# Values times W2 ahead of attention, and the second normalisation inside it

**Trace summary.** The page is one execution under the profiler, slowest core; times in us unless marked ns, Lnnn a source line. Parts: engine busy times, 40 slices in busy tenths (PEclk is TensorE's granted clock), DMA queues, the critical chain, the costliest instruction groups (busy, mean ns, idle before and its releaser), DMA issues.

```text
span 2165.4 us, 24672 instructions
## 1 busy us (share of the span) xinstructions
PE 2113.1 (98%) x9736; PEld 970.2 (45%) x9736; DVE 1314.9 (61%) x1588; ACT 633.5 (29%) x784; POOL 147.7 (7%) x107
## 2 busy tenths in 40 slices
PE   8987999999999999999999999999799999999998
PEld 4444444444444444444444444444344444444443
DVE  4877766556556556656655655655478655555553
ACT  4868433322322333332242333233122100000000
POOL 0332000000000000000000000001365000000000
PEclk9998999999999999999999999999999999999999
DMA  6856463453453354354345345335899999999994
GB/s 225 303 215 243 115 162 88 115 147 87 107 148 94 96 133 120 87 123 138 87 112 150 87 106 144 98 93 117 236 283 219 256 255 266 263 263 267 265 267 123
DMA packets 531050, 362.87 MB, mean 168 GB/s; under 512 B 470337, under 2 KB 470337, under 8 KB 522305
## 3 DMA queue, kind: packets, MB, share of 16 engines
q1 hardware_dynamic: 531008, 362.33, 60.7%
HBM read 209.20 MB, written 35.65 MB: 113 GB/s over the span
## 4 chain that ended last, share of the span: by engine, by line
PE 63%; issue 24%; DVE 5%; DMA 3%; ACT 2%; POOL 1%; SPq 1%; POOLq 0%; ACTq 0%; DVEq 0%
PE ps L726 28%; PE ps L706 28%; PE ps L745 5%; POOL work_region L553 1%; PE ps L599 1%; DMA work_region<-in_L_gnn_value_dram 1%; DMA work_region<-work_region 1%; PE ps L606 1%; DVE work_region L1217 1%; DVE key_region L1197 1%; DVE rmax L1219 1%; SPq L443 1%; DMA work_region<-o_scr 1%; DVE value_region L1202 1%; DVE work_region L1252 0%
## 5 line engine op out<-in xcount | busy, mean ns | idle before, releaser
L726 PE MATMUL ps<-key_region,work_region 128*128 128x512 f16 x3072 | 671.5, 380 | 4.3 <-DVE work_region L1252 3.6
L706 PE MATMUL ps<-value_region,work_region 128*128 128x512 f16 x3072 | 670.0, 380 | 2.3 <-DVE work_region L1282 2.3
L726 PEld LDWEIGHTS ps<-key_region,work_region 128*128 128x128 f16 x3072 | 301.0, 98 | 367.7 <-DVE work_region L1252 4.6
L706 PEld LDWEIGHTS ps<-value_region,work_region 128*128 128x128 f16 x3072 | 300.9, 98 | 366.3 <-DVE work_region L1282 2.8
L789 PE MATMUL ps<-key_region,value_region 128*128 128x512 f16 x2048 | 442.2, 379 | 0.0
L956 ACT ACTIVATE work_region<-work_region 128x1024 f32<-128x1024 f32 x128 | 135.2, 1057 | 651.9 <-DVE work_region L1252 647.0
L1223 DVE TENSOR_TENSOR work_region<-work_region 128x1024 f16<-128x1024 f32 x128 | 156.8, 1225 | 254.5 <-ACT work_region L976 254.5
L789 PEld LDWEIGHTS ps<-key_region,value_region 128*128 128x128 bf16 x2048 | 200.4, 98 | 241.6
L1252 DVE SCALAR_TENSOR_TENSOR work_region<-ps,r_s,work_region 128x512 f32<-128x512 f32 x256 | 190.8, 748 | 179.3 <-PE ps L726 178.7
L964 ACT ACTIVATE work_region<-work_region,nbias,sc 128x1024 f32<-128x1024 f32 x128 | 158.5, 1238 | 129.5 <-DVE nbias L1272 128.9
L1217 DVE TENSOR_TENSOR work_region<-work_region 128x1024 f32<-128x1024 f32 x128 | 157.8, 1233 | 4.4
(11 more groups left out here) (124 smaller groups left out, 976.7 us busy)
## 6 DMA issues: line engine op xcount, KB each, us to landing
work_region<-in_adj_dram SPq DMA_DIRECT2D x64, 2048.0 KB, 8.4
work_region<-in_L_gnn_value_dram SPq DMA_DIRECT2D x16, 1024.0 KB, 7.8
work_region<-in_x_dram SPq DMA_DIRECT2D x11, 1024.0 KB, 7.8
value_region<-in_L_gnn_key_dram SPq DMA_DIRECT2D x8, 1024.0 KB, 9.8
q_scr<-work_region SPq DMA_DIRECT2D x8, 1024.0 KB, 5.4
work_region<-q_scr SPq DMA_DIRECT2D x32, 256.0 KB, 8.1
o_scr<-work_region SPq DMA_DIRECT2D x32, 256.0 KB, 8.3
work_region<-o_scr SPq DMA_DIRECT2D x8, 1024.0 KB, 5.9
```

The lines of the kernel that those rows point to most:

```text
L706: last = pe.matmul(bank(6), pT[m][:, lh * (SC // P) + k, :], VV[:, (SC // P) * m + k, rh, :], start=(m == 0 and k == 0 and i == 0), stop=( ...
L726: last = pe.matmul(bank(n % 4), qT[s[1]][:, lh, a, :], KT[:, rh, a, n * D:(n + 1) * D], start=(i == 0), stop=(i == 3 * DB - 1))
```

**Old kernel.**

- Time, median of 3: 2169.69 us
- Profiled execution: its own time, span: 2167.19 us, 2165.4 us
- PE busy: 2113.1 us (98%), 9736 matmuls
- DVE busy: 1314.9 us (61%)
- ACT busy: 633.5 us (29%)
- POOL busy: 147.7 us (7%)
- DMA: 362.87 MB, mean 168 GB/s
- Granted TensorE clock, mean: 0.989

**Task.**

```python
h = relu(layernorm(x))
q = h @ Wq.T + bq;  k = key @ Wk.T + bk;  v = value @ Wv.T + bv
scores = (q @ k.T) / sqrt(N) * adj
prob = softmax(where(abs(scores) < 1e-5, -1e9, scores))
x1 = x + (prob @ v) @ Wm.T + bm
h2 = relu(layernorm(x1))
out = x1 + adj @ (h2 @ weight) + bias
```

**Patch.**

- Values are scaled and split by groups (`split_upper`, `split_lower`), turned by DMA and multiplied with W2 on TensorE: 14 tiles of values among the scores of tile 0, 18 among those of tile 1. The results are split into VV.
- The context of a tile, out of bank 6 or 7 in turn, times the inverse of the sum and added to x + bias, is x1 at once. Statistics, normalisation, split, turning and a store of the turned h2 follow per tile, inside the attention step of two tiles later. o_scr and the projection stage are gone; only the support products stay behind attention.
- Exponentials are written in place over the scores, and the adjacency rows of tile t+2 are loaded after p_lo instead of exp_made.
- W2 and W1 are split in the query stage (groups 3 and 4), not behind it. Values are bounded by a root of a sum of squares instead of a largest magnitude.
- Loops of the query stage are unrolled. In the convolution GpSimd adds the last bias, and the misses are summed ahead of the last two outputs.

```diff
@@ TensorE: tile 0, tile 1, the context and the support
+            def value_tile(v):
+                g = v // GT
+                pe.wait_ge(value_turned[TURNED_TO[g]], value_turnings(g))
...
+                for lh, rh in ((0, 0), (0, 1), (1, 0)):
+                    for a in range(DB):
+                        last = pe.matmul(value_bank(v), value_T[TURNED_TO[g]][:, lh, v % GT, a, :], w2hl[:, a, rh, :],
+                                         start=(n == 0), stop=(n == 3 * DB - 1))
+                        n += 1
+                last.then_inc(value_product, 1)
...
+            def first_step():
+                for n in range(CH):
+                    later = range(GT * (n + 2), min(GT * (n + 3), NT))
+                    for t in later[:2]:
+                        turn_key(t)
+                    pe.wait_ge(key_hi, GT * (n + 1))
+                    pe.wait_ge(key_lo, GT * (n + 1))
+                    score_chunk((0, 0), n, n >= 4)
+                    for t in later[2:]:
+                        turn_key(t)
+                    for v in early_values(n):
+                        value_tile(v)
...
+                    if not c:
+                        first_step()
+                    else:
+                        for n in range(CH):
+                            score_chunk(s, n, True)
+                            if isinstance(t, int) and t == 1:
+                                for v in late_values(n):
+                                    value_tile(v)
                 if c:
                     t = idx(c)
-                    wait_from(pe, context_made, t)
+                    if not isinstance(t, int) or t >= 2:
+                        pe.wait_ge(x1_made, t - 1)
...
-            project(0)
-            project(1)
-            pe.wait_ge(w1_back, 16)
-            pe.wait_ge(context_made, NT)
-            for g in range(NG):
-                if g + 2 < NG:
-                    project(g + 2)
+            support(0)
+            pe.wait_ge(x1_made, NT)
+            for g in range(1, NG):
                 support(g)
@@ VectorE: the residual and the second normalisation of one tile
+            def first_x1(c):
+                t = idx(c)
+                dve.wait_ge(context_quarter, HC * t + HC)
+                dve.wait_ge(xb_made, t + 1)
+                dve.scalar_tensor_tensor(X, bank(6 + c[1]), linv[:, 2:3], X, ALU.mult, ALU.add).then_inc(x1_made, 1)
+                dve.wait_ge(x1_made, t + 1)
+                norm.rebase(NORM_MARKS * t)
+                norm.mark(dve.bn_stats(stats[:, 0, :], X))
+                norm.settle()
+                dve.memset(linv[:, 3:4], 0.0)
+                norm.mark(dve.bn_aggr(mv[:, 0, :], stats[:, 0, :]))
+                norm.settle()
+                dve.tensor_scalar(mv[:, 0, 1:2], mv[:, 0, 1:2], EPS, None, ALU.add).then_inc(var4_made, 1)
+
+            def normalise2(u):
...
+                dve.wait_ge(x1_stored, 16 * u + 16)
+                dve.tensor_scalar(X, X, mv[:, 0, 0:1], rs[:, 0:1], ALU.subtract, ALU.mult).then_inc(xn4_made, 1)
@@ SyncE: the order of a tile's transfers
+            for t in range(2, NT):
+                store_x1(t - 2)
+                load_x(t - 1)
+                turn_h2(t - 2)
+                turn_probs(t, 0)
+                store_h2(t - 2)
+                for m in range(1, HC):
+                    turn_probs(t, m)
+                if t + 2 < NT:
+                    attention_loads(t + 2)
```

More of the change, by code:

```diff
@@ L43 @@
 SC = N // HC
+EARLY = 14
 KB = 1024
@@ L116, in program @@
         key32 = view(VR, 0, 64, F32).rearrange("p (t d) -> p t d", d=D)
[L117 to L119 removed]
+        xg = [rows32(R, 8 * n) for n in range(2)]
         hT = [view(r, kb, 8, F16).rearrange("p (h a n) -> p h a n", h=2, a=DB) for r, kb in ((KR, 0), (R, 16))]
@@ L258, in idx, with value_bank, early_values, late_values @@
             return 2 * tile[0] + tile[1]
-        def value_home(g):
-            return 1 + (g - 1) % 3 if g else 0
         def key_bank(t):
[L265 to L277, removed]
+            return bank(t if t < 2 * GT else GT + t % 2)
+        def value_bank(v):
+            return bank(GT + v % GT if v >= EARLY else GT + 2 + v % 2)
+        def early_values(n):
+            return range(2 * n - 2, 2 * n) if n else ()
+        def late_values(n):
+            return range(EARLY + 3 * n, EARLY + 3 * n + 3) if n < 6 else ()
+        SPLIT_AFTER = {(0, 0): 1, (0, 2): 2, (0, 4): 3, (0, 6): 4, (1, 0): 5, (1, 1): 6, (1, 2): 7}
+        HOME = (0, 1, 0, 1, 2, 3, 2, 3)
+        TURNED_TO = (0, 1, 0, 2, 0, 2, 0, 2)
+        def home_loads(g):
+            return 16 * HOME[:g + 1].count(HOME[g])
+        def value_turnings(g):
+            return 16 * TURNED_TO[:g + 1].count(TURNED_TO[g])
+        def wait_split_free(eng, g):
+            if g == 0:
+                eng.wait_ge(q_product, DB * NG)
+            elif g == 1:
+                eng.wait_ge(q_stored[1], 16 * NG // 2)
+            elif g == 5:
+                eng.wait_ge(keyT_made, NT)
+            else:
+                before = 4 if g == 6 else g - 1
+                eng.wait_ge(value_turned[TURNED_TO[before]], value_turnings(before))
         def turned_count(t, m):
@@ L294, in attention_steps, with group @@
             step(None, (last, 1))
[L296 to L312, removed]
+        def group(k):
+            return divmod(k, 2) if 0 <= k < NG else None
         @block.sync
@@ L355, in _ @@
-            group_loads(NG - 1, 1)
-            store_queries(NG - 4, 0)
-            store_queries(NG - 3, 1)
-            def load_values(g):
-                sp.dma_start(value_homes[value_home(g)], group_rows(value, g)).then_inc(value_loaded[value_home(g)], 16)
+                sp.dma_start(q_scr[k * GT:(k + 1) * GT].rearrange("s p m -> p s m"),
+                             qst[k % 2].rearrange("p s h a n -> p s (h a n)")).then_inc(q_stored[k % 2], 16)
+            for k in range(NG):
+                group_loads(k)
+                if k == 1:
+                    sp.wait_ge(weight_product, 2 * DB + 2)
+                    sp.dma_start(w1_s, w1.rearrange("(a p) d -> p a d", p=P)).then_inc(w1_in, 16)
+                if k >= 3:
+                    store_queries(k - 3)
@@ L455, in _ @@
-            load_context(0)
+            store_queries(NG - 2)
+            sp.wait_ge(q_stored[0], 16 * NG // 2)
+            for t in range(2):
+                load_query(t)
+            sp.wait_ge(q_product, DB * NG)
+            load_values(1)
+            store_queries(NG - 1)
+            turn_values(0)
+            load_values(2)
+            turn_values(1)
+            load_values(3)
+            sp.wait_ge(value_product, GT)
+            turn_values(2)
+            sp.wait_ge(keyT_made, GT * 7)
@@ new lines, in _ @@
+            load_values(4)
+            turn_values(3)
+            sp.wait_ge(value_product, 2 * GT)
+            split_done(3)
+            sp.dma_start(tt[1], adj[rows(1), :]).then_inc(adj_in[1], 16)
+            sp.wait_ge(keyT_made, NT)
+            load_values(5)
+            sp.wait_ge(value_product, 3 * GT)
+            turn_values(4)
+            load_values(6)
+            sp.wait_ge(value_product, 4 * GT)
+            turn_values(5)
+            load_values(7)
+            sp.wait_ge(value_product, 5 * GT)
@@ new lines, in load_x, with store_x1, turn_h2 @@
+            def load_x(t):
+                if t == 0:
+                    sp.wait_ge(value_product, NT)
+                else:
+                    sp.wait_ge(h2_lo, t)
+                sp.dma_start(X, x[rows(t), :]).then_inc(x_in, 16)
+            def store_x1(t):
+                sp.wait_ge(x1_made, t + 1)
+                sp.dma_start(x1_scr[rows(t), :], X).then_inc(x1_stored, 16)
+            def turn_h2(t):
+                sp.wait_ge(h2_hi, t + 1)
+                sp.wait_ge(h2_lo, t + 1)
+                wait_from(sp, h2_stored, 16 * t)
+                sp.dma_start_transpose(h2T, h2hl.rearrange("p h d -> p (h d)")).then_inc(h2_turned, 16)
@@ L456, in _ @@
             load_x(0)
-            turn_probs(NT - 1)
-            sp.wait_ge(exp_made, HC * NT)
-            sp.wait_ge(w2_stored, 16)
-            sp.dma_start(w2p.rearrange("p a h d -> p (a h d)"), w2_scr).then_inc(w2_back, 16)
             sp.dma_start(b1_b, b1.rearrange("(a d) -> a d", a=1).to_broadcast([P, D])).then_inc(b1_in, 16)
+            turn_probs(0, 2)
+            turn_probs(0, 3)
+            attention_loads(2)
+            for m in range(HC):
+                turn_probs(1, m)
+            attention_loads(3)
@@ new lines, in _ @@
+            for t in range(2, NT):
[8 more added lines that the diff above has]
+                    attention_loads(t + 2)
+            store_x1(NT - 2)
+            load_x(NT - 1)
+            turn_h2(NT - 2)
+            sp.dma_start(tt[0], adj[rows(0), :]).then_inc(adj5_in[0], 16)
@@ L495, in _ @@
-            sp.wait_ge(x1b_stored, 16 * NG)
+            load_h2(0)
+            load_h2(1)
+            store_h2(NT - 2)
```

(202 more changed lines are left out.)

828 lines of the change are left out of this document (318 added, 510 removed).

**Forecast.** The tensor engine was taken to bound the kernel nearly everywhere, so only holes could be won: 2169.7 - 12 (hand-over to scores) - 9 (hand-over to projection) - 1 (end) = 2147.7; predicted 2148 us, range 2134 to 2162.

**Effect.** New time over old: 1.0244, so slower.

The changed kernel takes 2222.99 us (median of 4 runs, 2218.72 to 2223.43) against 2168.99 us for the kernel before, measured beside it (median of 4): the ratio is 1.0244, 95% interval 1.0229 to 1.0259. It is 54 us slower, where 22 us less was forecast. The profiled span grew from 2165.4 to 2221.6 us.

A forecast was written before the change was run, and what follows sets the result against it.

The forecast's parts named there:

- it stays hidden: Attention loop: statistics, normalisation and a split add an estimated 4 us per tile on VectorE, busy 754.75 of 1270 us, without cost.
- strongest way to the other side: x1's store behind a 2 MB load, or second normalisation, delays score evictions 1 us per tile; about 2185 us; slower 0.06.
- The hand-over to the scores and tiles 0 and 1: From normalised queries to scores, 130 to 240 us: earlier weight splits and value products win back some 12 of 29 us.
- The product costs the same wherever it stands: 384 context products with W2 (88.1 us) become 384 value products with W2, as long each, 216 ns at full clock.
- The hand-over from attention: Attention to projection: 7.5 us idle and 2.9 us of clock; support(0) stands ready behind the last context; 9 us back.
- the projection's wait of 12.0 us: Hand-over from attention to projection: the group of projection products waited 12.0 us, all for the residual line on VectorE.
- The end: End of the kernel, where the tensor engine idles 6.1 us: summing the misses earlier gives perhaps 1 us.
- The loop was to give nothing: Attention loop: tensor engine busy 1263.20 of 1270 us at full clock, and the change takes no work from it.

**Why the prediction was wrong.**

**The main cause: a wait for a store, in every tile.** The change lets the second normalisation write over x1 in place, so VectorE must first see x1's store landed. That 256 KB store is issued behind a 2 MB adjacency load and lands 8.4 us after its issue. VectorE stands still for 3.2 us in front of the normalisation (31 waits, 100.1 us) with two score evictions behind it, TensorE runs out of score banks, and a tile takes 1.78 us longer (53.5 us over 30 score stages). With the store issued ahead of the adjacency load and nothing else changed, the kernel took 2171.06 us; with the normalisation writing to a place of its own and the queue left as it was, 2166.92 us; the changed kernel takes 2222.99 us. Both ways the loop, from the first to the last context product, fell from 1337.9 to 1284.4 us, which is 5.4 us below the kernel before.

**The step that failed: "it stays hidden".** The prediction added about 4 us of VectorE work per tile to an engine busy 59% of the loop and concluded that it cost nothing. For the work that was right: with the wait gone TensorE has no hole in the scores and every added instruction is still there (VectorE is then busy 66% of the loop, some 2.7 us more per tile, an estimate from 781.10 us in 1180 against 754.75 in 1270). What was never costed is what those instructions wait for. The forecast named this very path as its strongest way to the other side, x1's store behind the adjacency load, priced it at 1 us per tile and gave a slower kernel a chance of 0.06; it measured 1.78 us per tile. (Its sum for that case was also a little low: 2147.7, some 30 us and 10 us make 2188, not 2185.)

The price stood in the profile of before. Its context store of the same 256 KB was issued behind the same 2 MB load and a query load:

```profile
766.22 0.94 SPq L398 DMA_DIRECT2D work_region<-in_adj_dram  x1
767.21 0.43 SPq L400 DMA_DIRECT2D work_region<-q_scr  x1
767.68 0.43 SPq L393 DMA_DIRECT2D o_scr<-work_region  x1
...
o_scr<-work_region SPq DMA_DIRECT2D x32, 256.0 KB, 8.3
```

It took a median of 8.3 us to land and no engine is recorded as waiting for it.

The order within a tile shows that the store had to be late. With a place of its own the store lands an estimated 14.0 us after the end of a context (issue at 5.6 us, then the median of 8.4), and the normalisation comes up at 12.2 us. In the changed kernel the first such tile already waited 3.31 us, yet TensorE ran through that tile's 96 score products in 20.88 us without a hole. What the wait did was to move everything behind it: in the next tile the wait was 5.17 us and TensorE's first hole 2.07 us, and in a tile of the settled loop the normalisation comes up at 15.5 us and the store lands at about 18.5. Late evictions make the masks, the exponentials and their last split late (x1 follows that split 6.5 us after the end of the context instead of 2), and the adjacency load and x1's store come behind it. That chain is read from the timelines and was not tested by itself. A wait of this kind has to be laid out to its steady state, not priced once.

On that queue the store pays for what is issued ahead of it: its landing fell from 8.4 to 3.3 us by moving it ahead of the load. By the Trainium skill, page "DMA: Bandwidth & Descriptors", section "Queues, rings and completion order", each DMA engine consumes descriptors in ring order, though a later one may finish its write before an earlier one; the two landing times fit that order.

**The hand-over to the scores and tiles 0 and 1: -12 us forecast, +18.6 us measured.** The prediction expected 12 us back from earlier weight splits and from value products among the key turnings. This step failed too, in its sign: 6.9 us were lost ahead of the first score and 11.7 us in tiles 0 and 1.

- The weights were split earlier, as told, but their largest magnitudes needed a reduction across partitions of their own. Behind such a reduction GpSimd's next instruction came 10.7 us later, in the middle of the query stage, whose remainders it makes. TensorE's waits for normalised rows there rose from 3.2 to 15.0 us. With that reduction left out they fell to 9.0 us and the first score started 4.8 us earlier, of 6.9 us lost; the kernel took 2219.17 us, which is not clear of noise. The kernel before has such a hole of 10.0 us behind its own late reduction; the change added one, and did not remove the old one (6.7 us here). What makes up the rest of the loss stays open.
- In tiles 0 and 1 value products were to fill the holes. But two of the four banks for turned keys went to the values, and VectorE, which evicts keys, scores and values and also splits and masks, holds up the next turning directly: TensorE waits 5.5 us twice where a split (2.35 us) and a mask (3.3 us) stand together. The stage takes 155.4 us, against 60.8 + 82.9 = 143.7. With tile 0's masks moved behind the odd score chunks the kernel gained nothing (2225.30 us): the waits for key evictions fell from 15.4 to 11.4 us, and the 4.0 us came back as 2.3 us of waiting for a turned value group and 1.7 us of slower TensorE work, most of it behind the holes, now three of 2.2 to 2.5 us instead of two of 5.5. What limits tile 0 stays open: VectorE is busy in only 91.4 of the stage's 155.4 us, and the two banks were not tested.

**What held.** The product costs the same wherever it stands (88.1 and 87.3 us). The hand-over from attention was to give 9 us and gave 9.1 us (182.2 - 82.9 - 90.2). The hit is in part luck: the projection's wait of 12.0 us is gone as forecast, but a wait of 4.6 us for the last tile's turned rows, which the forecast did not have, took its place; with the normalisation in a place of its own that wait was 1.5 us and the hand-over gave 14.5 us. The end was to give 1 us and gave 1.3. The loop was to give nothing and gives 5.4 us once the wait is out. So the change with the normalisation in a place of its own is even with the kernel before, ratio 0.9994 (0.9984 to 1.0003): 20.6 us lost ahead of the loop stand against 5.4 us won in it, 14.5 us behind it and 1.2 us at the end.

**What to carry to other kernels.**

When work moves into a loop that another engine bounds, a busy share does not say whether it fits. List what each new instruction waits for, above all a store's landing, find its landing time behind what is issued ahead of it on that queue, and see what stands behind the waiting instruction in its engine's order. An in-place write over something that is being stored turns a store that nobody watched into a term of the loop; 2 KB per partition for a place of its own, or issuing the small store ahead of the large load, takes it out again.

**What the runs showed of the hardware.**

- A 256 KB store issued behind a 2 MB load landed in a median of 8.4 us, ahead of it in 3.3 us; the load itself went only from 8.4 to 8.9 us.
- A hole costs TensorE more than its recorded wait: 45.8 us of waits were recorded in 31 holes and 53.5 us came back. Products start 216 ns apart but are shown with 379 ns, so each hole hides 0.16 us in the busy time, 5.1 us in all.
- Products behind a hole can run slower. Behind holes of 2.2 to 5.5 us in tile 0, 24 products took 6.2 to 6.7 us instead of 5.34 (granted clock 0.66 from 220 to 230 us, 1.00 from 210 to 220). Behind most holes of the loop (1.60 us at 816 us, 2.07 us at 427 us) 12 products took the same 2.76 us as without a hole; behind one of 2.09 us at 1595 us they took 4.27 us.
- GpSimd's reduction across partitions shows as 0.37 us in the trace, and the next GpSimd instruction came 10.0 us later in the kernel before, and 10.7 and 6.7 us later in the changed kernel.
